# The experts' third layer in float32 with its rows stationary, weighed by the router on VectorE

## What was changed

Layer 3 takes the relu's result as it is, in float32, as the stationary operand (four tiles of 128 tokens), with the third weights moving. Its result has tokens on partitions, so that the router's weight is one number per partition: VectorE multiplies each expert's result by it and adds it to the output tile in one instruction. The output tile begins as x plus the weighed biases, which come from one matmul. The router's 64 rows are written twice, over 128 partitions. GpSimd's product, VectorE's two passes around it, the wide router weights, the transposes back and the split of the third weights (in the stage ahead) are gone. The softmax stands behind the second `h1_low` on VectorE, and the second `layer1` ahead of `logits` on TensorE. The store of the second unit is in two halves.

```diff
-                    if 13 <= b < 16:
+                    if 13 <= b < 15:
                         low(b - 13)
...
-                    if 12 <= b < 15:
+                    if 12 <= b < 14:
                         k = b - 12
...
-                for i in range(STEPS_ALL):
-                    e = i % EXPERTS
-                    pool.wait_ge(S("relu2"), i + 1)
-                    pool.wait_ge(S("router_wide"), 1)
-                    wait(pool, S("hw_low"), i - 1)
-                    pool.tensor_tensor(by_batch(HW[i % 2][:, :]), by_batch(R2[i % 2][:, :]), over_tokens(e), ALU.mult)\
-                        .then_inc(S("hw_full"), 1)
...
-                    pe.wait_ge(S("hw_low"), i + 1)
-                    in_halves(pe, b_yt[u][:, :], WS[2].at(e, ALL), HWS[i % 4].at(ALL), False, e == EXPERTS - 1)\
-                        .then_inc(S("product3"), 1)
...
+                    pe.wait_ge(S("relu2"), i + 1)
+                    wait(pe, S("weighed"), i - 1)
                     for t in range(T):
...
+                        mm = pe.matmul(bank3(i, t // 2)[:, t * P:(t + 1) * P], R2[i % 4][:, t * P:(t + 1) * P],
+                                       m.W3[:, i % EXPERTS, :], start=True, stop=True)
+                        if t % 2 == 1:
+                            mm.then_inc(S("product3"), 1)
...
+                layer1(1)
                 logits()
-                layer1(1)
                 for i in range(STEPS_ALL):
-                    if i == 1:
-                        rows()
...
+                    if i == 0:
+                        pe.wait_ge(S("router_ready"), 1)
+                        pe.transpose(b_w[0:EXPERTS, 0:P], LG[:, :], m.IDENT[:, :]).then_inc(S("router_turned"), 1)
+                    if i == 1:
                         pe.wait_ge(S("router_rows"), 1)
+                        pe.matmul(b_w[:, P:2 * P], W8[:, :], m.BO[:, :], start=True, stop=True)\
+                          .then_inc(S("bias_product"), 1)
...
-                    wait(act, S("hw_high"), i - 1)
-                    wait(act, S("hw_full"), i - 1)
...
+                    wait(act, S("product3"), 2 * (i - 3))
...
+                relu1(1)
+                h1_high(1)
                 act.wait_ge(S("logits_shifted"), 1)
                 act.activation(LG[:, :], LG[:, :], ACT.Exp, accum_out=CO[:, 1:2]).then_inc(S("router_exp"), 1)
-                relu1(1)
-                h1_high(1)
...
+                def weigh(i, half, last):
+
+                    u, e = divmod(i, EXPERTS)
+                    at = slice(half * 2 * P, (half + 1) * 2 * P) if last else ALL
...
+                    op = dve.scalar_tensor_tensor(out=O[u][:, at], in0=bank3(i, half)[:, at], scalar=LG[:, e:e + 1],
+                                                  in1=O[u][:, at], op0=ALU.mult, op1=ALU.add)
...
                 h1_low(0)
-
+                h1_low(1)
...
                 for i in range(STEPS_ALL):
-                    weigh_high(i)
                     if i + 2 < STEPS_ALL:
                         h1_low(i + 2)
-                    weigh_low(i)
-                    if i == EXPERTS + 4:
-                        update(0)
-                update(1)
+                    if i == 4:
+                        with_bias(1)
+                    if i >= 2:
+                        weigh(i - 2, 0, False)
+                weigh(STEPS_ALL - 2, 0, False)
+                weigh(STEPS_ALL - 1, 0, True)
+                weigh(STEPS_ALL - 1, 1, True)
```

More of the change, by code:

```diff
@@ L1619, in low @@
                     dve.wait_ge(S("weights_high"), k + 1)
-                    dve.tensor_tensor(m.WS[k].low[:, :, :], (m.W1, m.W2, m.W3)[k][:, :, :], m.WS[k].seen[:, :, :],
+                    dve.tensor_tensor(m.WS[k].low[:, :, :], (m.W1, m.W2)[k][:, :, :], m.WS[k].seen[:, :, :],
                                       ALU.subtract)
@@ L1784, in _ @@
                 for b, u in batches():
-                    if 12 <= b < 15:
+                    if 12 <= b < 14:
                         k = b - 12
-                        act.activation(m.WS[k].high[:, :, :], (m.W1, m.W2, m.W3)[k][:, :, :], ACT.Copy)\
+                        act.activation(m.WS[k].high[:, :, :], (m.W1, m.W2)[k][:, :, :], ACT.Copy)\
                            .then_inc(S("weights_high"), 1)
@@ L1828, in experts @@
         MEAN = mem.sb("batch_mean", P, OWN)
[L1829 to L1833, removed]
+        FT = mem.sb("feat_turned", P, P // OWN, OWN)
+        LG = mem.sb("router_probs", P, EXPERTS)
+        CO = mem.sb("router_cols", P, 2)
+        W8 = mem.sb("router_rows", EXPERTS, P)
         HS = [Halves(mem, f"ex_ht{u}", P, N) for u in range(UNITS)]
@@ L1836, in experts @@
         H1 = [Halves(mem, f"ex_h1_{k}", P, N) for k in range(4)]
[L1837 to L1840, removed]
+        R2 = [mem.sb(f"ex_r2_{k}", P, N) for k in range(4)]
         O = [mem.sb(f"ex_out{u}", P, N) for u in range(UNITS)]
@@ L1843, in experts, with bank3 @@
         b_2 = mem.banks("ex_b_2", 2)
[L1844 to L1853, removed]
+        b_3 = mem.banks("ex_b_3", 2)
+        b_r, b_w = mem.banks("ex_b_router", 2)
+        b_h = b_3
+        def bank3(i, half):
+            return b_w if i == STEPS_ALL - 1 and half == 1 else b_3[i % 2]
         with nc.Block() as block:
@@ L1858, in _ @@
             def _(sp):
[L1859 to L1863, removed]
+                for first, count, known in ((0, 4, 0), (4, 2, 1), (6, 2, 2)):
+                    u, at = divmod(first, 4)
+                    if first == 0:
+                        sp.wait_ge(S("weighed"), EXPERTS)
+                    wait(sp, S("x4"), known)
+                    sp.dma_start(out[first * P:(first + count) * P, :].rearrange("(g p) d -> p g d", p=P),
+                                 tiles(O[u][:, at * P:(at + count) * P], count)).then_inc(m.out_stored, 16)
+                sp.wait_ge(m.out_stored, 16 * 3)
             @block.gpsimd
@@ L1897, in layer3 @@
                 def layer3(i):
[L1898 to L1902, removed]
-                    pe.wait_ge(S("hw_low"), i + 1)
-                    in_halves(pe, b_yt[u][:, :], WS[2].at(e, ALL), HWS[i % 4].at(ALL), False, e == EXPERTS - 1)\
-                        .then_inc(S("product3"), 1)
-                def turn_back(u):
-                    pe.wait_ge(S("y_kept"), u + 1)
+                    pe.wait_ge(S("relu2"), i + 1)
+                    wait(pe, S("weighed"), i - 1)
                     for t in range(T):
-                        mm = pe.transpose(b_y[u][:, t * P:(t + 1) * P], YT[u][:, t * P:(t + 1) * P], m.IDENT[:, :])
-                    mm.then_inc(S("y_turned"), 1)
+                        mm = pe.matmul(bank3(i, t // 2)[:, t * P:(t + 1) * P], R2[i % 4][:, t * P:(t + 1) * P],
+                                       m.W3[:, i % EXPERTS, :], start=True, stop=True)
+                        if t % 2 == 1:
+                            mm.then_inc(S("product3"), 1)
                 def turn_h(u):
@@ L1926, in logits @@
                     pe.wait_ge(S("feat_kept"), 1)
[L1927 to L1936, removed]
+                    pe.matmul(b_r[:, 0:EXPERTS], FT[:, :, :], m.WR[:, :], start=True, stop=True)\
+                      .then_inc(S("logits"), 1)
                 turn_h(0)
@@ L1949, in _ @@
                     layer2(i)
-                    if i == 2:
+                    if i == 0:
+                        pe.wait_ge(S("router_ready"), 1)
+                        pe.transpose(b_w[0:EXPERTS, 0:P], LG[:, :], m.IDENT[:, :]).then_inc(S("router_turned"), 1)
+                    if i == 1:
                         pe.wait_ge(S("router_rows"), 1)
+                        pe.matmul(b_w[:, P:2 * P], W8[:, :], m.BO[:, :], start=True, stop=True)\
+                          .then_inc(S("bias_product"), 1)
                     if i >= 2:
                         layer3(i - 2)
[L1955 to L1958, removed]
                 layer3(STEPS_ALL - 2)
                 layer3(STEPS_ALL - 1)
-                turn_back(1)
             @block.scalar
@@ L1984, in relu2 @@
                     act.wait_ge(S("product2"), i + 1)
-                    wait(act, S("hw_high"), i - 1)
-                    wait(act, S("hw_full"), i - 1)
-                    act.activation(R2[i % 2][:, :], b_2[i % 2][:, :], ACT.Relu, bias=m.BNC[:, EXPERTS + e:EXPERTS + e + 1],
+                    wait(act, S("product3"), 2 * (i - 3))
+                    act.activation(R2[i % 4][:, :], b_2[i % 2][:, :], ACT.Relu, bias=m.BNC[:, EXPERTS + e:EXPERTS + e + 1],
                                    scale=m.BNA[:, EXPERTS + e:EXPERTS + e + 1])\
                        .then_inc(S("relu2"), 1)
-                def keep_y(u):
-                    act.wait_ge(S("product3"), EXPERTS * (u + 1))
-                    act.activation(YT[u][:, :], b_yt[u][:, :], ACT.Copy).then_inc(S("y_kept"), 1)
                 ht_high(0)
@@ L1999, in _ @@
                 act.wait_ge(S("feat"), 1)
```

(41 more changed lines are left out.)

## What the kernel has to compute

```python
feat = jnp.mean(x, axis=0)                      # over the 16 batches
w = jax.nn.softmax(feat @ Wr + br, axis=-1)     # 8 weights for each of the 512 rows
h = jnp.einsum('bfd,edh->bfeh', x, W1) + b1
h = jax.nn.relu(_bn(h, g1, be1, m1, v1))
h = jnp.einsum('bfeh,ehk->bfek', h, W2) + b2
h = jax.nn.relu(_bn(h, g2, be2, m2, v2))
y = jnp.einsum('bfeh,ehd->bfed', h, Wo) + bo
return jnp.einsum('bfed,fe->bfd', y, w)
```

## The kernel as it stood

| | |
|---|---|
| time, median of 3 | 673.72 us (673.55 to 679.01) |
| profiled execution | 672.99 us, span of its slowest core 671.3 us |
| spans of the 8 cores | 665.5 to 671.3 us |
| TensorE, VectorE, ScalarE, GpSimd busy | 88%, 78%, 68%, 62% of the span |
| experts' stage on that core | from about 597 us to the end |
| 608 to 612 us: TensorE busy, granted clock | 4.00 of 4 us, 0.54 |
| 612 to 618 us | 4.31 of 6 us, 1.00 |
| 618 to 625 us | 6.19 of 7 us, 0.53 |
| 640 to 655 us | 13.13 of 15 us, 1.00; VectorE 15.00 of 15 us |

### Its profile

How to read it: one execution, slowest core, us unless ns; L and a number is a source line. 1 busy time by engine, 2 the same in 40 slices (tenths; PEclk the granted TensorE clock), 3 DMA queues, 4 the chain that set the end, 5 groups by cost and what they waited for, 6 DMA issues and landing times. The chain is left out here.

```text
span 671.3 us, 15433 instructions; the slowest of 8 cores (665.5 to 671.3 us)
## 1 busy us (share of the span) xinstructions
PE 592.9 (88%) x4811; PEld 476.9 (71%) x4811; DVE 525.8 (78%) x1524; ACT 455.0 (68%) x944; POOL 414.3 (62%) x548
## 2 busy tenths in 40 slices
PE   4399898999956899999999999999998799968984
PEld 3399797888845667877777777777763578956652
DVE  3768778878767679999999999999976849424895
ACT  1488687878747888888888888888842233205671
POOL 3145455464242589999999999999993815012452
PEclk9789899999977999999999999999997899987897
DMA  7552120000001000000000000000000000000001
GB/s 226 160 137 73 49 60 31 1 1 1 2 0 27 12 11 12 11 11 11 8 8 11 12 12 11 12 11 13 9 1 1 0 1 1 1 0 0 1 0 33
DMA packets 17458, 16.56 MB, mean 25 GB/s; under 512 B 5304, under 2 KB 11424, under 8 KB 17376
## 3 DMA queue, kind: packets, MB, share of 16 engines
q1 hardware_dynamic: 15744, 15.29, 8.2%
q10 hardware_dynamic: 1632, 0.27, 0.2%
HBM read 12.67 MB, written 0.79 MB: 20 GB/s over the span
## 5 line engine op out<-in xcount | busy, mean ns | idle before, releaser
L1278 DVE SCALAR_TENSOR_TENSOR mb_conv<-mb_b_proj,conv_w,mb_conv 128x511 f32<-128x511 f32 (+1 forms) x141 | 104.2, 743 | 6.5 <-ACT mb_conv L1059 3.9
L580 PE MATMUL gat_b_o<-gat_wh,gat_probs_t 128*128 128x128 f32 x512 | 69.6, 279 | 1.3 <-ACT gat_probs_t L684 1.3
L580 PEld LDWEIGHTS gat_b_o<-gat_wh,gat_probs_t 128*128 128x128 f32 x512 | 62.8, 193 | 2.9 <-ACT gat_probs_t L684 2.2
L332 POOL TENSOR_TENSOR rstd<-rstd,minus_half 128x4 f32<-128x4 f32 x16 | 16.8, 1050 | 76.7 <-DVE rstd L429 76.7
L1228 POOL TENSOR_TENSOR mb_y_gated<-mb_y,mb_z 128x256 f32<-128x256 f32 x64 | 47.8, 746 | 16.3 <-DVE mb_y L1325 16.3
L1290 DVE TENSOR_TENSOR mb_seg_exp<-mb_seg_exp,mb_xh 128x512 f32<-128x512 f32 x64 | 52.5, 820 | 4.3 <-ACT mb_seg_exp L1092 4.3
L1199 POOL TENSOR_TENSOR mb_xdt<-mb_xh,dt 128x256 f32<-128x256 f32 x64 | 45.7, 714 | 16.1 <-ACT mb_xh L1104 16.1
L1203 POOL TENSOR_TENSOR mb_xd<-mb_xh,d_wide 128x256 f32<-128x256 f32 x64 | 52.8, 824 | 0.0
L947 PEld LDWEIGHTS mb_b_y<-mb_xdt,mb_seg_exp 128*64 128x64 f32 x1024 | 40.4, 137 | 17.2 <-issue 15.3
L1092 ACT ACTIVATE mb_seg_exp<-mb_b_seg 128x512 f32<-128x512 f32 x64 | 38.5, 601 | 18.8 <-PE mb_b_seg L911 18.6
L947 PE MATMUL mb_b_y<-mb_xdt,mb_seg_exp 128*64 128x64 f32 x1024 | 50.0, 228 | 0.0
(11 more groups left out here) (332 smaller groups left out, 1900.8 us busy)
## 6 DMA issues: line engine op xcount, KB each, us to landing
x_turned<-in_x_turned SPq DMA_DIRECT2D x16, 256.0 KB, 3.8
X<-in_x_rows SPq DMA_DIRECT2D x16, 256.0 KB, 4.4
mb_ct<-mb_xbc SPq DMA_DIRECT2D x16, 128.0 KB, 2.2
seg_rows_in<-cum_rows SPq DMA_DIRECT2D x128, 2.0 KB
neg_mask<-in_adj SPq DMA_DIRECT2D x4, 256.0 KB, 7.7
w<-in_L_ffn_W SPq DMA_DIRECT2D x2, 512.0 KB
seg_rows_in<-cum_rows SPq DMA_DIRECT2D x64, 4.0 KB
w<-in_L_ffn_Wo SPq DMA_DIRECT2D x1, 512.0 KB
```

Of the source, the lines that this page charges most:

```text
L580: mm = pe.matmul(b_o[u][:, t * P:(t + 1) * P], PT[t % 2][:, s, :], WH[b % RING][:, s, 0:128], start=(s == 0), stop=(s == T - 1))
L1278: op = dve.scalar_tensor_tensor(out=dst, in0=bank_of(b, k)[:, 0:N - back], scalar=m.CW[:, g, 3 - back:4 - back], in1=dst, op0=ALU.mult, op ...
```

## A guess before measuring

ScalarE was to bound the experts' loop at about 2.18 us a step. Start 612 us, 32 for steps, 3 for low clock and router, 4 for the end: 651; plus 2.4 from span to median, 653.5 us, range 648 to 663.

## Measured

Change in run time: -2.7%.

| | before | after |
|---|---|---|
| time, median | 673.63 us (673.32 to 679.01) | 655.42 us (654.78 to 655.67) |
| ratio | | 0.973, 95% interval 0.9711 to 0.9749 |
| span of the slowest core | 671.3 us | 653.6 us |
| GpSimd busy over the span | 62% | 59% |

A forecast was written before the change was run, and what follows sets the result against it.

The forecast's parts named there:

- The main cause: Experts' loop: VectorE's three passes, about 3.05 us a step beside GpSimd's product and 0.68 without, fall to 1.45 us.
- The step that missed: Layer 3 on TensorE: four float32 matmuls of 128 columns at 117 ns each, 0.47 us of 1.85 us a step.
- The limit: Experts' loop after the change: ScalarE, with two relus and one copy, sets the step at about 2.18 us.
- the low clock and the router's waits: Experts' stage: steps at TensorE's low clock and waits for the router add 3 us.
- The shorter tail: End of the experts' stage: a copy, four transposes and an addition fewer, included in the sum without its own figure.
- The other side: Experts' loop: TensorE stays at low clock, 3.5 us a step, about 674 us; within 1% 0.05, over 1% slower 0.02.

## Review

### Why the prediction came close, and which steps of it missed

**The main cause, foreseen and shown.** VectorE set the old pace: three passes a step, 1092, 1012 and 950 ns on average where they take 0.68 us alone (at 644.86 us of the same trace, for one), because GpSimd's product ran beside them: without it they average 685 to 690 ns. The prediction said so, and the change takes away both the product and two of the three passes. Most of the gain lies in the loop, from the first to the last step's second relu: 49.5 us before and 35.1 after on the slowest core, 14.4 of the 19.5 us that the experts' stage lost there.

Either half of the change is nearly enough by itself. With GpSimd's product alone taken out of the kernel before, and layer 3 left as it was, the time fell from 673.08 to 658.58 us, and the loop took 35.2 us. With a GpSimd product of the old size put back into every step of the changed kernel, the time was 657.38 us and the loop 36.1 us. So the gain can't be shared out between the two halves: what counts is that VectorE's work for a step falls under TensorE's. As a mean over the eight cores the stage took 71.9 us before, 57.1 without the product, 55.1 in the changed kernel with a product, and 54.3 in the changed kernel. Waiting for the product's result was little of it: 1.2 us of VectorE's idle time in the whole stage before. The float32 form gave TensorE no shorter step: 2.28 us, against 2.06 in the kernel before without the product.

**What the passes wait for.** In the kernel before, twelve passes from 626 us on start inside GpSimd's product, 0.03 us into it or later, and each ends 0.55 to 0.56 us after it; one that starts 0.01 us into it, at 654.79 us, takes 0.68 us. With a GpSimd product put back into the changed kernel, whose result nothing reads, the residual, which reads two operands from SBUF, went from 0.69 to 1.37 us, and the fused pass, which reads one of them from PSUM, kept its 0.74 us, also where it began inside the product (0.73 us).

**The step that missed: what a float32 matmul costs.** The prediction took a busy time of 16.8 us over 144 records in the stage ahead as 117 ns for a float32 matmul of 128 columns. The program issues 72 of them there (8 calls of 9): each leaves two records. Their price is 16.8 / 72 = 0.233 us there and 0.223 us in layer 3, so layer 3 is 0.89 us, where the three long matmuls cost 0.69, and TensorE needs 1.38 + 0.89 = 2.27 us a step instead of 1.85. With two of the four matmuls issued twice, a step grew by 0.45 us and the time to 662.60 us.

**The limit was named wrongly, and its number came close by luck.** The prediction made ScalarE the new limit, at 2.18 us a step, the sum of its three mean durations. The measured step is 2.28 us, with TensorE busy 15.00 of 15 us and ScalarE waiting for it 0.28 us in each step. ScalarE's sum overstates its need too: without GpSimd's product the old kernel ran steps of 2.06 us with the same three instructions, as a relu overlaps what follows it by 0.09 to 0.10 us there (630.16 + 0.78 = 630.94, and the copy begins at 630.84 us). TensorE was priced 0.42 us a step too low and ScalarE at least 0.1 us too high; that the larger of these two figures lies 0.1 us from the measured step is luck.

**The front and the tail.** The forecast had the loop begin at about 612 us, and the first second relu came at 612.59. It gave 3 us to the low clock and the router's waits. The trace shows both: TensorE idle for 2.0 us, then a clock of 0.50 from 613.5 to 620.3 us, and the first three steps took 621.71 - 612.59 = 9.1 us where three at 2.28 would be 6.8, so 2.3 us. Two other cores show the same; on the remaining five the clock rose later, the wait was under 1 us and no fall followed, and their stage took 54.0 to 54.3 us against 54.7. With the router's old order in the changed kernel the wait and the fall after it went: on the two cores where the clock was up early the stage took 51.2 and 51.3 us, but on the slowest core, where it rose late, 53.6 us, only 1.1 us less. The tail, from the last second relu to the end, fell from 9.7 to 5.9 us: GpSimd's last product, VectorE's pass behind it, the copy, the transposes and the addition are gone. With the product alone taken out of the kernel before, the tail was 8.1 us. The shorter tail was in the sum, though without a number of its own.

**The 1.9 us by which the forecast was low.** On the slowest core the loop began 0.6 us later than forecast, took 35.9 us up to the end of the last second relu where the sum had 35, and the rest took 5.1 us where it had 4; from the span to the time there were 1.8 us where it had 2.4. Together that is about 2 us.

**The other side.** The way to no gain was a clock of 0.53 through the whole loop. It did not come: from 625 to 649 us the granted clock is 1.00, with TensorE always busy.

### What to carry to other kernels

Before a matmul's price is read as busy time over count, count what the program issues: a float32 matmul leaves two records here (144 for 72, 128 for 64). When two engines read the same memory side by side and one of them sets the pace, look at where its long instructions end: if that is a fixed time after the other engine's (0.55 us here), there are two remedies, to take the other's work away or to take passes away from the engine that sets the pace, and here either one brought most of the gain. A step for which the sums of two engines lie within a few tenths of a microsecond (1.85 and 2.18 us here) should be forecast with either as the limit.

### What the runs showed that was not expected

The loop of the kernel before, without GpSimd's product, reaches 2.06 us a step, less than the changed kernel's 2.28, since three float32r matmuls of 512 columns cost TensorE 0.69 us and four float32 ones of 128 cost 0.89. The changed kernel is faster by 3.2 us all the same (655.42 against 658.58), 2.2 of it from the last second relu to the end: 5.9 against 8.1 us.

The length of the old stage differed by core, from 68.7 to 74.2 us; why is not shown. After the change all eight lie between 54.0 and 54.7 us.
